# A mixture-of-experts attention kernel: attention products in 32-column tiles in slot 0, two value tiles in slot 1, a third buffer for the halves of the expert inputs, another order on VectorE

### Which function is being tuned?

```python
def _gate(x, Wsel):
    s = jax.nn.sigmoid(jnp.einsum('bsd,hed->bhse', x, Wsel))
    _, idx = jax.lax.top_k(s, K)
    mask = jax.nn.one_hot(idx, E, dtype=s.dtype).sum(-2)
    return s * mask

def _moe_attn(x, Wq, Wk, Wv, Wo, Wsel_v, Wsel_o):
    q = _rope(jnp.einsum('bsd,hdp->bhsp', x, Wq))
    k = _rope(jnp.einsum('bsd,hdp->bhsp', x, Wk))
    gv = _gate(x, Wsel_v)
    v = jnp.einsum('bsd,bhse,hedp->bhsp', x, gv, Wv)
    att = jax.nn.softmax(jnp.einsum('bhsp,bhtp->bhst', q, k) / np.sqrt(P), axis=-1)
    o = jnp.einsum('bhst,bhtp->bhsp', att, v)
    go = _gate(x, Wsel_o)
    return jnp.einsum('bhsp,bhse,hepd->bsd', o, go, Wo)

...
    src2 = _moe_attn(src, Wq, Wk, Wv, Wo, Wsel_v, Wsel_o)
    src = _ln(src + src2, ln1_g, ln1_b)
    src2 = jax.nn.relu(src @ W1 + b1) @ W2 + b2
    return _ln(src + src2, ln2_g, ln2_b)
...
    xn = _layernorm(x, axis=-1)
    return x + _L0_attn_ref(xn, ...) + _L0_ffn_ref(xn, ...)
```

### What does the change do?

The product AT is issued as two 32-column tiles for each head instead of one of 64 columns. AC moves from slot 1 to slot 0 on TensorE and on ScalarE, where its copy stands between UH 0 and UH 1. V 1 moves from slot 2 to slot 1 on TensorE. On VectorE U 2 now stands ahead of CH 1, and U 3 ahead of V 0. On ScalarE UH 2 moves to slot 1. The halves u_h and u_l have three buffers, and the waits follow (`UB`). GpSimd's table is as before.

```diff
@@ -29,31 +29,32 @@
 PAIRS = B * HP
 SLOTS = 8
 UNITS = 2 * SLOTS
+UB = 3
 
 
 PRO, FIRST, INNER, LAST, TAIL = range(5)
 BEHIND = ("AT", "AC", "ON", "U", "UH", "UL", "J", "YA")
 AHEAD = ("P", "V", "QK", "ST", "QH", "QL", "SO", "RP", "RS", "PA", "PB", "RA", "PC", "VN", "SQ", "SK", "EX", "CH")
 
-PE_FILL = [[("P", 0), ("P", 1), ("P", 2), ("P", 3), ("AT", 0)],
-           [("AC", 0), ("V", 0)],
-           [("J", 0), ("V", 1), ("J", 1)],
+PE_FILL = [[("P", 0), ("P", 1), ("P", 2), ("P", 3), ("AT", 0), ("AC", 0)],
+           [("V", 0), ("V", 1)],
+           [("J", 0), ("J", 1)],
            [("V", 2), ("J", 2), ("J", 3)],
            [("V", 3), ("J", 4), ("V", 4)],
            [("QK", 0), ("J", 5), ("QK", 1)],
            [("V", 5), ("J", 6), ("V", 6)],
            [("V", 7), ("ST", 0), ("ST", 1), ("J", 7)]]
-ACT_FILL = [[("P", 0), ("P", 1), ("P", 2), ("P", 3), ("EX", 0), ("UH", 0), ("UH", 1)],
-            [("AC", 0), ("VA", 0), ("PA", 0)],
-            [("UH", 2), ("UH", 3), ("VN", 0)],
+ACT_FILL = [[("P", 0), ("P", 1), ("P", 2), ("P", 3), ("EX", 0), ("UH", 0), ("AC", 0), ("UH", 1)],
+            [("UH", 2), ("VA", 0), ("PA", 0)],
+            [("UH", 3), ("VN", 0)],
             [("UH", 4), ("UH", 5)],
             [("UH", 6), ("PB", 0)],
             [("QH", 0), ("QH", 1), ("UH", 7)],
             [("SQ", 0), ("SK", 0)],
             [("SO", 0), ("SO", 1)]]
 DVE_FILL = [[("CH", 0), ("ON", 0), ("U", 0), ("U", 1)],
-            [("CH", 1)],
-            [("U", 2), ("V", 0), ("U", 3)],
+            [("U", 2), ("CH", 1)],
+            [("U", 3), ("V", 0)],
             [("V", 1), ("U", 4), ("V", 2), ("U", 5)],
             [("V", 3), ("U", 6)],
             [("V", 4), ("QL", 0), ("QL", 1), ("U", 7)],
@@ -196,8 +197,8 @@
         pt_c = sb("pt_c", [NP, 2, TT, S])
         oo = sb("oo", [NP, 2, S])
         uf = sb("uf", [NP, 2, S])
-        u_h = sb("u_h", [NP, 2, S], f32r)
-        u_l = sb("u_l", [NP, 2, S], f32r)
+        u_h = sb("u_h", [NP, UB, S], f32r)
+        u_l = sb("u_l", [NP, UB, S], f32r)
         a_out = sb("a_out", [4 * STRIP, S])
         stats = sb("stats", [NP, TT, 6])
         mv = sb("mv", [NP, TT, 2])
@@ -576,7 +577,7 @@
                     elif name == "UL":
                         of = it - 1 if kind != TAIL else it
                         pool.wait_ge(uh_done, of * E + e + 1)
-                        nc.gpsimd.tensor_tensor(u_l[:, e % 2], uf[:, e % 2], u_h.bitcast(f32)[:, e % 2], ALU.subtract).then_inc(ul_done, 1)
+                        nc.gpsimd.tensor_tensor(u_l[:, e % UB], uf[:, e % 2], u_h.bitcast(f32)[:, e % UB], ALU.subtract).then_inc(ul_done, 1)
                     elif name == "RP":
                         if e == 0:
                             proj_done()
@@ -807,7 +808,8 @@
                     turned_before(6)
                     for k in range(TT):
                         for j in range(2):
-                            mm = nc.tensor.matmul(o[j * P:(j + 1) * P, :], v_sb[:, k, j, :], pt_e[:, j, k, :], start=k == 0, stop=k == TT - 1)
+                            for c in range(0, P, STRIP):
+                                mm = nc.tensor.matmul(o[j * P + c:j * P + c + STRIP, :], v_sb[:, k, j, c:c + STRIP], pt_e[:, j, k, :], start=k == 0, stop=k == TT - 1)
                     mm.then_inc(w_full, 1)
 
                 def attend_causal():
@@ -833,7 +835,7 @@
                     for i in range(KC):
                         c = slice(i * NP, (i + 1) * NP)
                         for k, (w, u) in enumerate(((wo_h, u_h), (wo_h, u_l), (wo_l, u_h))):
-                            mm = nc.tensor.matmul(ybank[i][:], w[:, e, c], u[:, e % 2], start=e == 0 and k == 0, stop=e == E - 1 and k == 2,
+                            mm = nc.tensor.matmul(ybank[i][:], w[:, e, c], u[:, e % UB], start=e == 0 and k == 0, stop=e == E - 1 and k == 2,
                                                   skip_group_check=True)
                     mm.then_inc(o_done, 1)
 
@@ -1096,8 +1098,8 @@
                         nc.scalar.activation(a_out[:], o[:], ACT.Copy).then_inc(free, 1)
                     else:
                         act.wait_ge(u_ready, of * E + i + 1)
-                        act.wait_ge(o_done, of * E + i - 1) if kind == TAIL or i > 1 else None
-                        nc.scalar.activation(u_h[:, i % 2], uf[:, i % 2], ACT.Copy).then_inc(uh_done, 1)
+                        act.wait_ge(o_done, of * E + i - UB + 1) if kind == TAIL or i >= UB else None
+                        nc.scalar.activation(u_h[:, i % UB], uf[:, i % 2], ACT.Copy).then_inc(uh_done, 1)
 
                 if kind in (PRO, TAIL):
                     for job in fills(kind, ACT_FILL):
```

### Where does the old version spend its time?

The page is one execution under the profiler, slowest core; times in us unless marked ns, Lnnn a source line. Parts: engine busy times, 40 slices in busy tenths (PEclk is TensorE's granted clock), DMA queues, the critical chain, the costliest instruction groups (busy, mean ns, idle before and its releaser), DMA issues.

```text
span 3395.7 us, 65565 instructions
## 1 busy us (share of the span) xinstructions
PE 3205.2 (94%) x18624; PEld 2406.3 (71%) x18624; DVE 2491.7 (73%) x4716; ACT 2011.8 (59%) x4637; POOL 1580.6 (47%) x1295
## 2 busy tenths in 40 slices
PE   1699999999999999999999999999999999997997
PEld 1577777777777777777777777777777777775886
DVE  6577777777777777777777777777777777775776
ACT  2466666666666666666666666666666666664443
POOL 4144355445444454335533554434544543345666
PEclk9999999999999999999999999999999999998999
DMA  5233333233333332333332332333333423324122
GB/s 167 69 77 87 88 94 87 69 84 102 84 84 84 85 100 75 79 89 101 77 85 71 101 99 66 87 98 88 84 80 73 117 71 82 87 63 122 63 81 75
DMA packets 116487, 295.24 MB, mean 87 GB/s; under 512 B 33889, under 2 KB 54625, under 8 KB 100065
## 3 DMA queue, kind: packets, MB, share of 16 engines
q1 hardware_dynamic: 116448, 294.78, 32.8%
HBM read 262.74 MB, written 31.98 MB: 87 GB/s over the span
## 4 chain that ended last, share of the span: by engine, by line
PE 82%; DVE 7%; issue 6%; ACT 3%; DMA 1%; POOL 1%; ACTq 0%; SPq 0%; DVEq 0%; POOLq 0%
PE bank L710 29%; PE bank L836 22%; PE bank L755 9%; PE bank L810 7%; PE bank L725 5%; PE bank L730 3%; PE bank L782 2%; PE bank L952 2%; PE bank L791 2%; DVE uf L1310 2%; ACT probs L1016 2%; DVE oo L1303 1%; PE bank L731 1%; PE bank L963 1%; ACT pt_e L1036 1%
## 5 line engine op out<-in xcount | busy, mean ns | idle before, releaser
L579 POOL TENSOR_TENSOR u_l<-uf,u_h 128x512 fp32r<-128x512 f32 x512 | 716.4, 1410 | 718.2 <-ACT u_h L1100 718.1
L1207 DVE TENSOR_REDUCE nmax<-bank 128x1 f32<-128x512 f32 (+3 forms) x1024 | 552.4, 580 | 305.6 <-PE bank L725 300.6
L710 PE MATMUL bank<-wv_h,xx 128*128 128x512 f32 x2048 | 754.9, 410 | 7.1 <-DVE vm L1228 7.1
L1016 ACT ACTIVATE probs<-bank,nmax 128x512 f32<-128x512 f32 (+3 forms) x1024 | 590.6, 609 | 254.1 <-DVE nmax L1207 254.1
L1100 ACT ACTIVATE u_h<-uf 128x512 fp32r<-128x512 f32 x512 | 321.8, 632 | 702.4 <-DVE uf L1310 686.9
L710 PEld LDWEIGHTS bank<-wv_h,xx 128*128 128x128 f32 x2048 | 386.3, 189 | 155.3 <-issue 59.6
L575 POOL TENSOR_TENSOR v_sb<-v_next,zero_hb 128x512 f32<-128x512 f32 x64 | 74.3, 1160 | 891.2 <-PE bank L810 875.9
L755 PEld LDWEIGHTS bank<-ident_sb,probs 128*128 128x128 f32 x3328 | 389.0, 141 | 106.7 <-issue 51.5
L755 PE MATMUL bank<-ident_sb,probs 128*128 128x128 f32 x3328 | 452.5, 274 | 1.6 <-ACT stackT L1091 0.9
L836 PE MATMUL bank<-u_h,wo_h 128*128 128x512 f32 x1024 | 427.9, 418 | 7.8 <-ACT u_h L1100 6.3
L1310 DVE TENSOR_TENSOR uf<-oo,go 128x512 f32<-128x512 f32 x512 | 421.4, 833 | 9.1 <-POOL u_l L579 6.9
(11 more groups left out here) (167 smaller groups left out, 5622.8 us busy)
## 6 DMA issues: line engine op xcount, KB each, us to landing
go<-go_d SPq DMA_DIRECT2D x256, 512.0 KB, 6.5
xx<-xs_d SPq DMA_DIRECT2D x128, 512.0 KB, 3.6
oo<-scale_d SPq DMA_DIRECT2D x128, 128.0 KB, 2.9
a_d<-a_out SPq DMA_DIRECT2D x128, 128.0 KB, 2.3
pt_c<-in_x SPq DMA_DIRECT2D x16, 512.0 KB, 4.7
st<-in_wv SPq DMA_DIRECT2D x16, 512.0 KB, 5.7
st<-in_wo SPq DMA_DIRECT2D x16, 512.0 KB, 7.3
go_d<-go_turned SPq DMA_DIRECT2D x256, 8.0 KB
```

Of the source, the lines that this page charges most:

```text
L579: nc.gpsimd.tensor_tensor(u_l[:, e % 2], uf[:, e % 2], u_h.bitcast(f32)[:, e % 2], ALU.subtract).then_inc(ul_done, 1)
L710: last = nc.tensor.matmul(out, lhs, rhs, start=n == 1, stop=n == 3 * len(chunks))
L1016: nc.scalar.activation(probs[:, s % 2, j, 0:w], sbank[j][:, 0:w], ACT.Exp, bias=nmax[:, 2 * s + j:2 * s + j + 1], **kw).then_inc(exp_done, 1)
L1207: nc.vector.tensor_reduce(nmax[:, 2 * s + j:2 * s + j + 1], sbank[j][:, 0:w], AX.X, ALU.max, negate=True).then_inc(nmax_ready, 1)
```

### How fast was the old version?

| what | before |
|---|---|
| time, median of 3 runs | 3394.34 us (3392.23 to 3401.13) |
| profiled execution, its own time | 3397.84 us |
| span of its profile | 3395.7 us |
| granted TensorE clock, mean | 0.991 |
| TensorE busy | 3205.2 us (94%) |
| VectorE busy | 2491.7 us (73%) |
| ScalarE busy | 2011.8 us (59%) |
| GpSimd busy | 1580.6 us (47%) |
| TensorE's share of the chain that ended last | 82% |

### What did the forecast say?

TensorE was taken to bound the loop: 0.7 us gained against waits of 0.4 to 2.1 us gave -0.3 to +1.4 us a pass, over 64 passes. With most blocking real, +0.95 us, 3455 us, range 3368 to 3490.

### What happened to the run time?

The edit cost 1.2% of the run time.

The change makes the kernel slower: 3438.18 us, median of 4 runs (3430.25 to 3443.69), against 3394.16 us for the kernel before; the ratio is 1.0118, 95% interval 1.0104 to 1.0133. The profiled execution took 3430.25 us, with a span of 3428.1 us (3395.7 before). It is the fastest of the four; the other three ran at a granted TensorE clock (its share of full speed) of 0.987 to 0.989 instead of 0.99.

The account below looks back on a forecast made before the run.

Parts of the forecast that it names:

- TensorE bounds the loop with one wait of 0.59 us a pass, and the new slots remove it: TensorE, 46.6 us a pass, stops once, ahead of scores awaiting ScalarE's softmax halves; reordering slots 0 and 1 removes the 0.59 us.
- The 32-column tiles save nothing: Products on TensorE: 0.9 ns a column in both tile shapes, and 4096 columns remain for each strip, so no saving.
- The third buffer is worth little, as its wait is rare: Buffers of the expert inputs' halves: a third one gains little, because the wait for a buffer is rare; no size given.
- Placing both products together saves one switch, 0.1 us, and so TensorE reaches the full scores 0.7 us earlier: TensorE: one tile-shape switch fewer, about 0.1 us; with the slot order, next full scores reached about 0.7 us earlier, near 1538.8.
- The slack of 1.44 us ahead of the full scores goes, since the input is held back by GpSimd's second low half: VectorE: third expert input, ahead of the gate choice, held until GpSimd ends; choice 1.1 us later, using up the softmax's slack.
- GpSimd, released early, blocks the choice by perhaps 1.6 us more: GpSimd's third low half and rotations run against VectorE's gate choice from 1535.1, blocking perhaps 1.6 us more.
- The sum: 0.95 us a pass: Whole pass: TensorE waits 0.4 to 2.1 us against 0.7 us gained; most blocking taken as real, +0.95 us, 3455 us.
- The way to the other side: GpSimd does not block, and the earlier arrival is kept, 3365 us: Strongest rival: GpSimd leaves VectorE's choice unblocked and TensorE keeps its earlier arrival, 3365 us; faster in all given 0.28.

### Why the forecast came out: the inputs ahead of the gate choice

The forecast was slower, 3455 us, with 3368 to 3490 us as the range. The change measured 3438 us, 44 us slower than before. The main cause is one move on VectorE: expert input 2 now runs ahead of the choice of experts, and GpSimd, which gets that input's low half to make earlier, holds the choice back. With input 2 alone put back behind the choice (and its high half on ScalarE with it) and everything else of the change kept, the kernel took 3368.6 us, so this move costs 70 us. The other move on VectorE, input 3 ahead of the first value tile, gives 27 us of them back: with both inputs put back the kernel took 3395.3 us. The order put alone into the kernel before (with ScalarE's copy of the causal product kept first) made it 3443.45 us.

*TensorE bounds the loop with one wait of 0.59 us a pass, and the new slots remove it.* Right. The wait was 43.3 us in 66 times, and 5.3 us in 3 times are left.

*The 32-column tiles save nothing.* Right. The product takes 3.64 us in 32 records where it took 3.65 us in 16. With tiles and third buffer taken out of the kernel that has the new slots and the old order, the time was 3396.3 against 3395.3 us. The Trainium skill ("TensorEngine Tiling (Array Packing)", When to Use Tiling) gives a factor of 2 for column tiling where the free dimension of the left-hand side is 64, and 4 where it is 32. By that rule the traces agree: cutting the 64-column product into halves doubles the factor and the number of pieces alike, and the time stayed.

*The third buffer is worth little, as its wait is rare.* Shown only with the inputs behind the choice, by the same two runs. With the new order and two buffers ScalarE waited 1.65 us a pass for the buffer of high half 2, so the wait is not rare there. What the third buffer is worth in the changed kernel was not measured.

*Placing both products together saves one switch, 0.1 us, and so TensorE reaches the full scores 0.7 us earlier.* Too small, and without effect on the time. Without its new wait TensorE would have started these scores 0.96 us earlier, counted from the attention product. The old wait cost 0.75 us from start to start rather than its 0.59, because the two transposes ahead of it drained first (1532.96 to 1533.93 us, now 1550.74 to 1550.96), and the products, value tiles and transposes up to it take 0.17 us less for the same work. But where TensorE waits at the full scores anyway, an earlier arrival only lengthens the wait. The pass grows by the delay of the softmax less the slack of 1.44 us, whatever the arrival gained.

*The slack of 1.44 us ahead of the full scores goes, since the input is held back by GpSimd's second low half.* Right that it goes. The input took 1.52 us where it takes 0.67 alone, and ended 0.54 us after GpSimd's operation. But this block is not new: before the change the same low half held an operation of the choice for 1.1 us (1.39 instead of 0.29 us), and the input has only taken its place. The row maximum behind the choice started 14.1 us after the attention product instead of 12.1 (1541.32 to 1555.45; before 1524.75 to 1536.82), 2.1 us later, where 1.1 to 2.7 us was forecast. 0.6 us of that was there before the input began, as the maximum of slot 1 started that much later with the new slots, as forecast.

*GpSimd, released early, blocks the choice by perhaps 1.6 us more.* The right mechanism and too large: two operations took 0.98 and 0.71 us instead of 0.29 each, 1.1 us in all. Holding GpSimd back until the choice was done, with no work taken away, brought both to 0.29 us, the wait from 1.57 to 0.43 us, and the kernel from 3438 to 3384 us. An operation more in VectorE's queue cannot explain that: the order was the same in both kernels. So 54 of the 70 us that the place of input 2 costs hang on this encounter. The Trainium skill ("SBUF — State Buffer", Who interferes with whom) says that a VectorE instruction with two inputs in SBUF contends with a GpSimd instruction that reads SBUF, that reductions on this chip do not, and that the pair of ports that the two engines share is an exclusive lock, so that the order of issue decides which one blocks. By that rule the traces agree: every lengthened operation in the pass shown is a `TENSOR_TENSOR` with both inputs in SBUF that began under GpSimd, while the gate products on the value tiles, which read one input from PSUM, keep their mean of 681 ns and the reductions behind them 687 ns.

*The sum: 0.95 us a pass.* It grew by 0.51 us. The forecast 0.95 stands for a maximum about 2.4 us later, of which 1.44 us is slack. The maximum came 2.06 us later, which is most of the difference: the two operations were blocked by 1.1 us where about 1.3 of the 1.6 was counted, and the rest of the delay was 0.95 where 1.1 was. TensorE then started the full scores 0.67 us later than before and won 0.16 us back behind them, where the two products with the output weights of slot 3 take 1.41 and 1.40 us from start to start instead of 1.49 and 1.48. The median is 44 us slower where the profiles differ by 32 us, so that part of the closeness to 3455 us is luck. The upper end of the range has a slip: a delay of 2.7 us gives a wait of 2.0 us, not 2.1.

*The way to the other side: GpSimd does not block, and the earlier arrival is kept, 3365 us.* GpSimd did block, and the new slots alone would not have given it either: 3396 us. What the forecast missed is that the low half of expert input 3, which GpSimd makes behind that of input 2 and two rotations, then ends last; TensorE waited 0.76 us a pass for it with the new slots alone, and 0.92 us with the tiles and the third buffer as well. So the gain of the slots is real but taken back one step further on. With input 3 kept ahead of the first value tile, as the change has it, and only input 2 put back, that wait fell to 0.46 us and the kernel took 3368.6 us, 0.8% faster than before: of the two moves on VectorE one pays and the other costs more.

### What carries over to other kernels?

When VectorE and GpSimd both read SBUF, a move in one queue changes who meets whom: before counting slack, list the two-input operations that will lie under the other engine's, and add to each what is left of that operation. Then ask which of these blocks are new, and which only change their victim. Ask what a job moved earlier releases on the third engine, as that comes earlier too, and may land on the chain; delaying it can be the gain. Once the bounding engine waits, arriving earlier at that wait is worth nothing. And a gap closed on the bounding engine is worth only the slack of the next producer down its queue, so look for the row that would end last after it.

### What did the runs show of the hardware?

Where GpSimd and VectorE met over several operations, their ends alternated. In the changed kernel, after GpSimd's low half of input 2 (to 1552.75) VectorE's waiting operation ended at 1552.90, GpSimd's rotation at 1553.50, and VectorE's next operation at 1553.64. A blocked operation's recorded length holds its wait, on both engines: with both inputs put back GpSimd's first rotation took 1.19 us, as input 3 of VectorE had got in ahead of it, and with input 2 alone put back, where none had, 0.74 us. In the run with VectorE's order alone and the copy first, a 64-column operation that takes 0.23 us was recorded at 1.14 us, so the price of an encounter is set by what is left of the other engine's operation, not by one's own.
